# Top-16 search of the last sequence: DVE takes the second half of one item between the parts of the first half of the next

## The edit

DVE's `top16_alone` is cut into four parts. `first8` (MAX8 of the scores) and `first8_out` (negated maximum and first strike) of item n + 1 are placed between and around `next8` (second MAX8) and `next8_out` (second strike) of item n. Two semaphores, `next_self` and `first_out`, carry the order within DVE. ACT's loop does the exp of all scores one item further on and copies the scores two items ahead, and moves the transposed weights (`move`) ahead of both; its pieces for finished tiles come last. PE makes the scores three items ahead. No operation is added or taken away.

```diff
@@ PE, tick1
                     take(BANK_Y)
                     scores(1, slot1(n + 1), n + 1)
-                if D_ITEMS <= n and n + 2 < ITEMS1:
                     scores(1, slot1(n + 2), n + 2)
+                elif n + 3 < ITEMS1:
+                    scores(1, slot1(n + 3), n + 3)
                 if 1 <= n <= ITEMS1:
                     transposes(1, n - 1, n == 1)
                 if 2 <= n <= ITEMS1 + 1:
                     values(1, slot1(n - 2), n - 2, n - 2 == ITEMS1 - 1)
+                if n == D_ITEMS:
+                    scores(1, slot1(n + 3), n + 3)
@@ ACT
+            exp_all_alone(D_ITEMS)
+            copy_scores(D_ITEMS + 1)
             for n in range(D_ITEMS, ITEMS1 + 2):
                 if D_ITEMS < n <= ITEMS1:
                     exp_rest(n - 1)
+                move(1, n - 2)
+                if n + 1 < ITEMS1:
+                    exp_all_alone(n + 1)
+                if n + 2 < ITEMS1:
+                    copy_scores(n + 2)
                 if n < ITEMS1:
-                    exp_all_alone(n)
                     between_items(n, BANK_X, BANK_X)
                     for b, i, f in gating(n - 2):
                         gates(b, i, f, BANK_X)
-                move(1, n - 2)
-                if n + 1 < ITEMS1:
-                    copy_scores(n + 1)
@@ DVE
-            def top16_alone(n):
-                s_n, w_n = s1[n % 2][:, 0:T_REAL], w_rest[n % 4]
+            def first8(n):
+                scores_read(n)
+                dve.max(m16[:, n % 2, 0:8], s1[n % 2][:, 0:T_REAL]).then_inc(top_self, 1)
+
+            def first8_out(n):
                 top = m16[:, n % 2, :]
-                scores_read(n)
-                settle(dve.max(top[:, 0:8], s_n))
+                dve.wait_ge(top_self, 1)
+                dve.sem_inc(top_self, -1)
                 dve.tensor_scalar(negmax[:, n % 3:n % 3 + 1], top[:, 0:1], -SCALE1, None,
                                   ALU.mult).then_inc(s_max, 1)
-                settle(dve.match_replace(w_n, top[:, 0:8], s_n, NEG))
-                settle(dve.max(top[:, 8:16], w_n))
-                dve.match_replace(w_n, top[:, 8:16], w_n, NEG).then_inc(s_rest, 1)
+                dve.match_replace(w_rest[n % 4], top[:, 0:8], s1[n % 2][:, 0:T_REAL], NEG).then_inc(first_out, 1)
+
+            def next8(n):
+                dve.wait_ge(first_out, 1)
+                dve.sem_inc(first_out, -1)
+                dve.max(m16[:, n % 2, 8:16], w_rest[n % 4]).then_inc(next_self, 1)
+
+            def next8_out(n):
+                w_n = w_rest[n % 4]
+                dve.wait_ge(next_self, 1)
+                dve.sem_inc(next_self, -1)
+                dve.match_replace(w_n, m16[:, n % 2, 8:16], w_n, NEG).then_inc(s_rest, 1)
@@ DVE, the stage
             dve.sem_inc(s_free, 1)
+            first8(D_ITEMS)
+            first8_out(D_ITEMS)
             for n in range(D_ITEMS, ITEMS1):
-                top16_alone(n)
+
+                if n + 1 < ITEMS1:
+                    first8(n + 1)
+                next8(n)
+                if n + 1 < ITEMS1:
+                    first8_out(n + 1)
+                next8_out(n)
                 item_end(n, BANK_X)
```

More of the change, by code:

```diff
@@ L154, in audio_tower @@
         top_self = sem("top_self")
+        next_self = sem("next_self")
+        first_out = sem("first_out")
         pk_self = sem("pk_self")
```

## The computation

```python
logit = jnp.einsum('bmd,bld->bml', qd * scale, kd)
_, idx = lax.top_k(logit, topk)            # topk = 16
k_sel = jax.vmap(lambda kk, ii: kk[ii])(k, idx)
v_sel = jax.vmap(lambda vv, ii: vv[ii])(v, idx)
aw = jax.nn.softmax(jnp.einsum('bmd,bmkd->bmk', q * scale, k_sel), axis=-1)
out = jnp.einsum('bmk,bmkd->bmd', aw, v_sel)
```

## Where the time went without the edit

| | before |
|---|---|
| measured, median of 3 runs | 3038.76 us (3037.04 to 3040.14) |
| profiled execution | 3035.7 us, span 3033.9 us |
| PE busy over the span | 2343.1 us (77%) |
| DVE busy over the span | 2103.2 us (69%) |
| ACT busy over the span | 1532.2 us (51%) |
| POOL busy over the span | 1860.9 us (61%) |
| first MAX8 of the last sequence's 48 items starts | 2434.1 us |
| last one starts | 2670.6 us |

### Its profile

The page is one execution under the profiler, slowest core; times in us unless marked ns, Lnnn a source line. Parts: engine busy times, 40 slices in busy tenths (PEclk is TensorE's granted clock), DMA queues, the critical chain, the costliest instruction groups (busy, mean ns, idle before and its releaser), DMA issues. The chain is left out here.

```text
span 3033.9 us, 45032 instructions
## 1 busy us (share of the span) xinstructions
PE 2343.1 (77%) x11680; PEld 1602.0 (53%) x11680; DVE 2103.2 (69%) x8078; ACT 1532.2 (51%) x3268; POOL 1860.9 (61%) x1780
## 2 busy tenths in 40 slices
PE   5677787787867677786777677877776688889999
PEld 3445555565645455564565455655555466644444
DVE  3444535444568877787888878788876678867776
ACT  2334535445545544554554544554444466666665
POOL 0253546456767777777777777777777023346776
PEclk7788988797977788778877888878878889999999
DMA  3122223223323333333333333333333010000000
GB/s 67 32 82 56 82 65 87 62 74 93 96 84 103 100 99 102 100 99 100 100 99 100 100 100 101 102 98 99 100 99 101 2 59 3 1 1 4 7 4 7
DMA packets 91891, 217.82 MB, mean 72 GB/s; under 512 B 37665, under 2 KB 40892, under 8 KB 91398
## 3 DMA queue, kind: packets, MB, share of 16 engines
q0 software_dynamic: 73728, 201.42, 23.2%
q1 hardware_dynamic: 17503, 13.49, 1.8%
q10 hardware_dynamic: 422, 0.16, 0.0%
HBM read 210.35 MB, written 1.53 MB: 70 GB/s over the span
## 5 line engine op out<-in xcount | busy, mean ns | idle before, releaser
L1642 POOL DMA_INDIRECT arena<-in_tables,idx x1536 | 1543.8, 1005 | 805.3 <-issue 452.3
L479 PE MATMUL psum<-att,v_b 125*17 125x125 f32 x3392 | 528.3, 311 | 50.6 <-PEq L475 50.6
L464 PE MATMUL psum<-ident,att 125*125 125x125 f32 x1696 | 325.1, 328 | 281.4 <-PEq L458 280.6
L464 PEld LDWEIGHTS psum<-ident,att 125*125 125x125 f32 x1696 | 280.7, 231 | 371.4 <-issue 359.0
L938 ACT ACTIVATE arena<-arena,vals 125x128 f32<-125x128 f32 x1536 | 465.7, 391 | 10.6 <-ACTq L934 6.5
L479 PEld LDWEIGHTS psum<-att,v_b 125*17 125x17 f32 x3392 | 343.7, 110 | 170.0 <-issue 78.1
L1364 DVE CUSTOM_DVE_ANT_0 arena<-arena,xn 125x128 f32<-125x128 f32 x1536 | 340.8, 286 | 84.4 <-DMA arena<-in_tables,idx 81.0
L596 PE MATMUL psum<-arena,ident 125*125 125x128 f32 (+1 forms) x2624 | 385.9, 307 | 4.3 <-PEq L593 4.2
L596 PEld LDWEIGHTS psum<-arena,ident 125*125 125x125 f32 x2624 | 348.9, 199 | 45.6 <-issue 28.2
L832 ACT ACTIVATE att<-att,negmax 125x746 f32<-125x746 f32 x144 | 131.8, 915 | 468.5 <-ACTq L831 465.0
L449 PE MATMUL psum<-QK,q_slot 128*125 128x512 f32 x384 | 250.5, 739 | 138.7 <-PEq L447 138.7
(11 more groups left out here) (170 smaller groups left out, 3270.1 us busy)
## 6 DMA issues: line engine op xcount, KB each, us to landing
arena<-in_tables,idx POOLq DMA_INDIRECT x1536
q_slot<-QK SPq DMA_DIRECT2D x384, 7.8 KB
arena<-in_W SPq DMA_DIRECT2D x2, 2048.0 KB, 10.2
arena<-in_x SPq DMA_DIRECT2D x5, 186.5 KB
stage<-in_mask SPq DMA_DIRECT2D x1, 793.5 KB
pkwq<-in_pkwq SPq DMA_DIRECT2D x1, 512.0 KB, 13.2
pkkeys<-in_pkkeys SPq DMA_DIRECT2D x1, 512.0 KB, 13.6
out<-h_tok SPq DMA_DIRECT2D x2, 250.0 KB
```

The costliest lines, as they stand in the source:

```text
L464: ins = pe.transpose(dst, pr[n % 3][:, ROWS * c:ROWS * (c + 1)], ident[0:ROWS, 0:ROWS])
L479: ins = pe.matmul(bank[BANK_O][row:row + VW, column:column + ROWS], v_b[:, par, h, c, :], pt[n % 2][:, ROWS * c:ROWS * (c + 1)], start=(c ...
L1642: pool.indirect_dma_start(out=G[:, c, r, :], out_offset=None, in_=t["tables"], in_offset=bass.IndirectOffsetOnAxis(ap=idx[p][:, k:k + 1], ...
```

## On the chip

Change in run time: +0.35%.

The changed kernel took 3047.16 us (median of 20 runs, 3040.74 to 3056.02) against 3037.61 us for the kernel before (20 runs beside them): a ratio of 1.0035, 95% interval 1.0027 to 1.0043. It is about 10 us slower, where 26 us faster was predicted. The profiled executions have spans of 3042.7 us after and 3033.9 us before.

What follows compares the result with a forecast made beforehand. DVE was taken to bound the last sequence's stage, with PE close behind. Savings of 21.2 + 8 - 3 = 26 us off 3038.8 us gave 3012.8 us, predicted as 3013 us, range 3003 to 3026 us.

Steps and rivals of the forecast that it cites:

- DVE's three waits for its own results: Last sequence's stage: DVE waits three times per item for its own last result; all 21.2 us should go.
- DVE's own work is 4.0 us per item: Last sequence's stage: DVE's four large and two small operations take about 4.0 us of an item's 5.0 us.
- the loop of exp and copy: New loop per turn: DVE's two MAX8s and negated maximum, ACT's exp and copy; 3.7 us, about 4.1 us with handoffs.
- ACT's pieces, once behind the copy, lie off the loop of exp, copy and MAX8: ACT's turn: pieces for finished tiles come behind the score copy, so off the new loop; no cost set for them.
- 8 us of the waits for scores: First MAX8's waits for copied scores, 22.1 us over the stage: only a part, taken as 8 us, should go.
- PE at 83% busy would cost 3 us: PE in the last stage: little room for a faster pace, so 3 us set against the gain.
- The way to a slower kernel that the prediction named: Move ahead of exp: exp, copy, MAX8 wait for POOL and PE; 0.1 us more per item gives 3044 us; slower: 0.03.

## Afterwards

### Why the prediction was wrong

**The main cause.** Two moves in ACT's order together make the kernel slower, not DVE's interleaving: ACT's pieces for finished tiles (small copies that PE waits for) came last in its turn, behind the exp and the score copy, and the move of the transposed weights came ahead of both. PE works in order and waits for the pieces at its own ones (16.6 us at the output projections over the stage, 2.2 us at most of them and 4.4 us at the longest, against 8.3 us before), does its next transposes late, and ACT's move, exp and score copy and DVE's next MAX8 follow late. DVE's idle time before the first MAX8 went from 22.1 us to 62.0 us. With the pieces alone put back ahead of the move, and everything else as changed, the kernel took 3014.2 us, against 3047.2 us for the changed kernel and 3036.8 us for the one before. With the pieces left last and the move put behind exp and score copy (one more buffer each for the weights and for the scores left over) it took 3020.9 us. And the late pieces alone, in the kernel before, cost only 4.8 us (3041.6 us). So with either link cut the interleaved kernel is faster than the one before; its loss needs both.

**That DVE's three waits for its own results would go: right.** They were 21.2 us over the stage and are now 0.2 us.

**That DVE's own work is 4.0 us per item: too much.** It was summed from the mean durations of the operations (and left out the third small one, 0.08 us). Back to back they overlap, each starting some 0.08 us before the recorded end of the last, and an undisturbed item takes 3.77 us, a short wait included (4.29 us before, three waits of 0.15 us included). DVE's busy time in the stage fell from 199.5 to 184.8 us. This was a gain that the prediction didn't have.

**That the loop of exp and copy is about as long as DVE's work: right in kind, too long in size.** The prediction had 4.1 us for the loop. Items of 3.77 us run several in a row, and in them the MAX8 starts 0.13 us after DVE's last operation has ended and 0.23 us after the end of the score copy, as it does where DVE plainly waits for the copy. So the loop bounds an undisturbed turn at 3.77 us, and DVE could do it in about 3.77 - 0.13 - 0.08 = 3.56 us (estimated from these distances and the usual overlap of 0.08 us).

**That ACT's pieces, once behind the copy, lie off the loop of exp, copy and MAX8: this step failed.** It was true of ACT's own order and false of the whole: the pieces have a reader, PE, which stands still for them, and PE's later work in the same loop is the transposes that the move waits for. The prediction counted 8 us of the waits for scores as won; they grew by 39.9 us. Five waits of 3.65 to 4.51 us belong to the output projections alone. With PE's projection moved one turn later, and ACT's order left as changed, these five fell to 0.44 us each and the kernel took 3029.2 us. The other waits that grew stand mostly behind pieces of the same kind: over the stage PE's waits went from 11.2 to 16.6 us at the gates and from 0.8 to 7.4 us at the transposes of the attention output. No run moved those alone.

**That PE at 83% busy would cost 3 us: not the limit.** PE keeps up with 3.77 us per item wherever it isn't made to wait. With the pieces in front it did the same work in a stage of some 219 us at a mean granted clock of 0.98, against 246 us at 0.93 in the changed kernel.

**The way to a slower kernel that the prediction named was half of the mechanism.** It said that the move ahead of the exp would tie exp, copy and MAX8 to POOL and PE, by an even 0.1 us per item. The tie exists, but an undisturbed item pays nothing for it; it only passes on a standstill of PE that begins elsewhere. With the move put behind exp and copy the kernel took 3020.9 us, 26 us less, and part of the delay came round by the scores instead (the score copy's wait rose from 2.3 to 23.5 us).

**The sum, as measured.** Over the stage's windows DVE's busy time fell by 199.5 - 184.8 = 14.7 us, and its waits for itself by 21.0 us; its waits for scores rose by 39.9 us. That is 4.2 us more, and the stage's windows are 5 us longer (246 against 241 us); the span is 8.8 us longer. The start of the stage came 1.2 us later, and 2.9 us more lie after the start of the last MAX8. These 2.9 us weren't traced to a cause; with the pieces put back they are gone too (363.3 us from that start to the end of the span, as before).

### What to carry to other kernels

When a small piece of work is moved to the end of an engine's turn because it is off that engine's own critical loop, ask which engine waits for it, and what that engine does next in its order: the price is paid there, and can come back through the loop. Ask also what the piece itself waits for: put in front, ACT's copy of the attention output once held the loop up by 5.95 us. Hand-over offsets between engines (here PE's projection in turn 6 for a copy that ACT makes in turn 7) are tuned to where in the turn the piece stands; whoever moves the piece must move the offset. And an interleaving has to be judged with these put right: with the pieces in front the change as a whole (DVE's new order, with scores made and copied earlier) gained 22.6 us (3036.8 to 3014.2 us).

### What the runs showed of the hardware

PE's clock made the standstills dearer. PE did nothing from 2517 to 2519 us, and in the stretch from 2521 to 2523 us the granted clock was 0.50, which is the lower level of 1.2 GHz; the score matmuls took 1.61 us instead of 1.02 us and the transposes 1.46 us instead of 0.82 us, 1.2 us more on a chain of about 7 us. But the kernel before has such stretches too: after its standstill of 1.67 us the granted clock was 0.50 from 2515 to 2517 us, and over the stage it was 0.92 and 0.94 there in the two halves against 0.93 after. So the clock isn't what makes the changed kernel the slower one. In the Trainium skill, the page "TensorE: Matmul & The Clock Gate", section "What's actually happening", says that the array gets half of its clock after idleness and all of it after sustained work; the trace agrees, with 0.50 and then 1.00 from 2525 us on.

That a wait in one engine's order holds all that stands behind it can be seen at PE: the transposes that came late had nothing to do with the finished tile's projection ahead of them. The Trainium skill, "PSUM — Partial Sum Buffer", section "Engine vs sequencer instructions", says that the queues of ScalarE and VectorE are strictly first in, first out and that matmuls start and complete in program order. By that rule a late piece delays all that follows, and these runs agree: 2.23 us of waiting at PE's projection came before 3.79 us at ACT's move and 3.65 us at DVE's MAX8.

DVE's operations of 746 elements overlap by about 0.08 us when none waits for the one just ahead; behind a semaphore raised by the operation just ahead, an idle gap of about 0.15 us stood in its place (7.0 us over 48 items in the kernel before). So such a dependence costs about 0.23 us by these two numbers, more than the gap that the profile shows as idle. Three of them in an item are 0.69 us; 0.21 us of that (0.13 + 0.08 us) is lost again to the wait for the score copy, which leaves 0.48 us, close to the measured 4.29 - 3.77 = 0.52 us.
